# State-space loop of an eight-layer kernel: a quarter of the input products go to GpSimd, two steps ahead

## The chip, the cores and the metric

The kernel runs on 8 cores of one Trainium2 chip. Each core computes two of the sixteen sequences, and no data passes between the cores. The metric is the device time of the slowest core, in microseconds (us), the median over several runs. The five engines are TensorE (PE in the profile, its weight loads PEld), VectorE (DVE), ScalarE (ACT), GpSimd (POOL) and SyncE (SP). Each works through a queue of its own in order, and the queues wait for one another through semaphores.

## The reference, cut to what matters

Eight layers follow one another (attention or a state-space block, then a feed-forward block, four times), each with a residual and a layer normalisation. The change lies in the fifth, the state-space block, in its scan over time:

```
A = -exp(A_log)                                   # [256, 16]
def step(h, inp):                                 # over 256 times, h is [256 channels, 16 states]
    d_t, B_t, C_t, x_t = inp
    dA = exp(d_t[..., None] * A)
    h = dA * h + (d_t * x_t)[..., None] * B_t[:, None, :]
    y = einsum('bdn,bn->bd', h, C_t)
    return (h, y)
...
y = ys + D * xt
y = y * silu(z)
return einsum('bld,md->blm', y, out_proj_w)
```

Here d is the step size delta, x the convolved input, and B and C are projections of x that are the same for all channels.

## The kernel before, in words

`Program.build` runs the layers one after the other, with a barrier of all engines between them. The state-space layer is `selective_scan` (tiles `m_...` in the profile). A core holds its two sequences of 256 times as 512 columns. The 256 channels are two halves of 128 partitions, and there are 16 states, so the scan is a loop of NQ = 32 steps; step q has state n = q // 2 and half k = q % 2. Each step works on tiles of 128x512:

- decay (ScalarE, L1581): `dA[q]` = exp(a * delta), written to one of two PSUM banks (RA = 2), so it waits until scan q - 2 has ended.
- input product (VectorE, L1687, function `inputs`): `dbu[q]` = dx * B(n), where B(n) is a PSUM bank; into one of three buffers (RD = 3).
- scan (VectorE, L1697): the recurrence over time, from `dA[q]` and `dbu[q]` to `h[q]` (RH = 4 buffers).
- readout product (GpSimd, L1543): `hc[q]` = h * C(n), where C(n) has been copied from PSUM to SBUF (`cs`, two buffers) by ScalarE (L1587), once per state, behind the decay of the even step. That copy waits until the readout product of step 2n - 3 is done.
- readout sum (TensorE, L1625): a product with the identity that adds `hc[q]` into a PSUM bank per half. In the profile it is two matmul records.
- broadcast (TensorE, function `broadcast`, L1611 for B and L1614 for C): a product with a selector that writes row n of B (or C) on all 128 partitions of a bank; two banks for each. On TensorE's queue, `broadcast(n + 2)` stands behind the readout sum of step 2n - 1 and ahead of that of step 2n.

VectorE's queue runs one input product ahead of the scan: input(q + 1), scan(q), input(q + 2), scan(q + 1), and so on. GpSimd's holds only the readout products, and ScalarE's the decays and the copies of C. Behind the loop VectorE gates the result, TensorE projects it, and `Tail` normalises it.

Of the kernel before, what the change touches and what calls it, by code (L numbers as in the profile page):

```python
# [12 lines left out]
ALU = mybir.AluOpType  # L13
# [3 lines left out]
P = 128  # L17
# [100 lines left out]
class Program:  # L118
# [1349 lines left out]
    def selective_scan(self, sb):  # L1468
# [3 lines left out]
        NST, KCONV, NCH = 16, 4, 2  # L1472
        NB = NTOK
        NQ = NST * NCH
        RA, RD, RH, RC = 2, 3, 4, 3
        DT = slice(64, 96)

        def sem(name):
# [28 lines left out]
        def main():  # L1507
            sz, xt, delta, dx, cv = (sb(n, [P, NCH, NB]) for n in ("sz", "xt", "delta", "dx", "cv"))
            bc, bc_hi, dbl = sb("bc", [64, NB], F32R), sb("bc_hi", [64, NB], F32R), sb("dbl", [P, NB])
            ab, en, rl, one, lw = (sb(n, [P, NCH, NB]) for n in ("abs", "en", "relu", "one", "log"))  # L1510
            dbu, h, hc, cs = (sb(n, [P, k, NB]) for n, k in (("dbu", RD), ("h", RH), ("hc", RC), ("cs", 2)))
            y = sb("gated", [P, NCH, NB])
            bX, bZ, bDBL, bDP, bB, bC, bY = (4, 7), (5, 6), 0, (4, 7), (0, 1), (2, 3), (5, 6)
            tail = [Tail(self, sb, s, ps[bank][:, 0:T], ps[bank][:, T:2 * T]) for s, bank in zip(range(S), (7, 4))]
            dA = [ps[bank][:] for bank in bDP]

            def after_first(t):

# [7 lines left out]
            b_ps, c_ps, c_kept = sem("b_broadcast"), sem("c_broadcast"), sem("c_kept")  # L1526
            dA_done, dbu_done, h_done, hc_done, sum_done = (sem("decay_ready"), sem("input_ready"), sem("state_ready"),
                                                           sem("readout_ready"), sem("readout_summed"))
            one_done, sp_step, delta_done = sem("one_plus_exp"), sem("softplus_step"), sem("softplus_done")
            y_done, chain, a_exp, a_neg = sem("gated_ready"), sem("dve_chain"), sem("a_exp"), sem("a_negated")  # L1530

# [3 lines left out]
            def gpsimd(pool, ahead):  # L1535
                ahead(pool)
                for q in range(NQ):
                    n = q // NCH
                    pool.wait_ge(h_done, q + 1)
                    pool.wait_ge(c_kept, n + 1)  # L1540
                    if q >= RC:
                        pool.wait_ge(sum_done, q - RC + 1)
                    pool.tensor_tensor(hc[:, q % RC, :], h[:, q % RH, :], cs[:, n % 2, :], ALU.mult).then_inc(hc_done, 1)  # L1543
                for s in range(S):
                    tail[s].pool(pool)

            def scalar(act, ahead):
                for k in range(NCH):
                    act.wait_ge(xz_ps, NCH + k + 1)
                    act.activation(sz[:, k, :], ps[bZ[k]][:], ACT.Silu).then_inc(sz_done, 1)  # L1550
                for k in range(NCH):
                    act.wait_ge(conv_done, k + 1)
                    act.activation(xt[:, k, :], cv[:, k, :], ACT.Silu, bias=cvec[:, k, 0:1]).then_inc(xt_done, 1)
                act.wait_ge(dbl_ps, 1)
                act.activation(dbl[DT, :], ps[bDBL][DT, :], ACT.Copy).then_inc(dt_kept, 1)
                act.activation(bc[0:32, :], ps[bDBL][0:32, :], ACT.Copy)
                act.activation(bc_hi[32:64, :], ps[bDBL][32:64, :], ACT.Copy).then_inc(bc_kept, 1)
                act.activation(am[:, 0, :], a_log[:, 0, :], ACT.Exp)
                ahead(act)

                for k in range(NCH):
                    act.wait_ge(dp_ps, k + 1)
                    act.activation(ab[:, k, :], ps[bDP[k]][:], ACT.Abs, bias=cvec[:, k, 1:2]).then_inc(ab_done, 1)
                for k in range(NCH):
                    act.wait_ge(ab_done, k + 1)
                    act.activation(en[:, k, :], ab[:, k, :], ACT.Exp, scale=-1.0).then_inc(en_done, 1)
                for k in range(NCH):
                    act.activation(rl[:, k, :], ps[bDP[k]][:], ACT.Relu, bias=cvec[:, k, 1:2]).then_inc(rl_done, 1)
                for k in range(NCH):
                    act.wait_ge(en_done, k + 1)  # L1570
                    act.activation(lw[:, k, :], en[:, k, :], ACT.Ln, bias=1.0).then_inc(lw_done, 1)

                act.activation(am[:, 1, :], a_log[:, 1, :], ACT.Exp).then_inc(a_exp, 1)
                act.wait_ge(a_neg, 1)
                for q in range(NQ):
                    n, k = divmod(q, NCH)
                    if q < NCH:
                        act.wait_ge(dx_done, k + 1)
                    if q >= RA:
                        act.wait_ge(h_done, q - RA + 1)  # L1580
                    act.activation(after_first(dA[q % RA]), after_first(delta[:, k, :]), ACT.Exp,  # L1581
                                   scale=am[:, k, n:n + 1]).then_inc(dA_done, 1)
                    if k == 0:
                        act.wait_ge(c_ps, n + 1)
                        if n >= 2:
                            act.wait_ge(hc_done, 2 * n - 2)
                        act.activation(cs[:, n % 2, :], ps[bC[n % 2]][:], ACT.Copy).then_inc(c_kept, 1)  # L1587
                for s in range(S):
                    tail[s].act(act)

            def tensor(pe, ahead):
                for bank, k in ((bX[0], 0), (bX[1], 1), (bZ[0], 2), (bZ[1], 3)):
                    s = slice(k * P, (k + 1) * P)
                    mm3(nc, ps[bank][:], wh[:, s], wl[:, s], self.XH[:], self.XL[:]).then_inc(xz_ps, 1)
                ahead(pe)
                for k in range(NCH):
                    pe.wait_ge(xt_done, k + 1)
                    m = nc.tensor.matmul(ps[bDBL][:], xp_w[:, k, :], xt[:, k, :], start=(k == 0), stop=(k == NCH - 1))
                m.then_inc(dbl_ps, 1)
                pe.wait_ge(dt_kept, 1)  # L1600
                for k in range(NCH):
                    nc.tensor.matmul(ps[bDP[k]][:], dt_w[DT, k * P:(k + 1) * P], dbl[DT, :], start=True,
                                     stop=True).then_inc(dp_ps, 1)
                pe.wait_ge(bc_low, 1)

                def broadcast(n):
                    if n >= 2:
                        pe.wait_ge(dbu_done, 2 * n - 2)
                    elif n == 1:
                        pe.wait_ge(bc_kept, 1)  # L1610
                    nc.tensor.matmul(ps[bB[n % 2]][:], sel[:, n * P:(n + 1) * P], bc[:], start=True, stop=True).then_inc(b_ps, 1)  # L1611
                    if n >= 2:
                        pe.wait_ge(c_kept, n - 1)
                    nc.tensor.matmul(ps[bC[n % 2]][:], sel[:, (NST + n) * P:(NST + n + 1) * P], bc[:], start=True,  # L1614
                                     stop=True).then_inc(c_ps, 1)

                broadcast(0)
                broadcast(1)
                pe.wait_ge(sz_done, NCH)
                for q in range(NQ):  # L1620
                    n, k = divmod(q, NCH)
                    if k == 0 and n + 2 < NST:
                        broadcast(n + 2)
                    pe.wait_ge(hc_done, q + 1)
                    nc.tensor.matmul(ps[bY[k]][:], self.idF[:], hc[:, q % RC, :], start=(n == 0),  # L1625
                                     stop=(n == NST - 1)).then_inc(sum_done, 1)
                for s in range(S):
                    pe.wait_ge(y_done, s + 1)
                    for t in range(KC):
                        for k in range(NCH):  # L1630
                            m = nc.tensor.matmul(tail[s].out_ps[:, t * P:(t + 1) * P],
                                                 y[:, k, s * T + t * P:s * T + (t + 1) * P], out_w[:, k, :],
                                                 start=(k == 0), stop=(k == NCH - 1))
                    m.then_inc(tail[s].y_ps, 1)
                for s in range(S):
                    tail[s].pe(pe)

            def vector(dve, ahead):
# [48 lines left out]
                    v.tensor_tensor(dbu[:, q % RD, :], dx[:, k, :], ps[bB[n % 2]][:], ALU.mult).then_inc(dbu_done, 1)  # L1687

                inputs(0)
                for q in range(NQ):  # L1690
                    if q + 1 < NQ:
                        inputs(q + 1)
                    dve.wait_ge(dbu_done, q + 1)
                    dve.wait_ge(dA_done, q + 1)
                    if q >= RH:
                        dve.wait_ge(hc_done, q - RH + 1)
                    v.tensor_tensor_scan(h[:, q % RH, :], dA[q % RA], dbu[:, q % RD, :], 0.0, ALU.mult, ALU.add).then_inc(h_done, 1)  # L1697
# [590 lines left out]
```

## Time and profile before

| | |
|---|---|
| median of 3 runs | 611.55 us (611.44 to 627.95) |
| the profiled execution, its own time | 612.27 us |
| its span on the slowest core (core 2) | 610.5 us |
| spans of the 8 cores | 601.6 to 610.5 us |
| the scan loop on core 2, first input product to last readout sum | 388.3 to 445.0 us |
| VectorE busy over the span | 459.2 us (75%) |

A profile shows one execution, and the rows are those of its slowest core. Times in a row are microseconds from the start of the span. "PEclk" is the share of full speed that TensorE's clock was granted: 1.00 is 2.4 GHz, 0.50 is 1.2 GHz. In a timeline row, what stands in brackets is the idle time of the engine ahead of the instruction and what ended it.

### The profile page before, as it was taken

To read this page: it belongs to the slowest core of one execution; us is meant where nothing else is said; L and a number is where in the kernel's file an instruction comes from. 1 tells how busy PE (TensorE), PEld (TensorE's weight loads), DVE (VectorE), ACT (ScalarE), POOL (GpSimd) and SP (SyncE) were. 2 spreads that over 40 slices of the span, in tenths; PEclk is the share of its full clock that TensorE was granted. 3 is DMA by queue.
4 is the path that set the end of the run, shared out by engine and by line. 5 is a ranking of instruction groups with operands and counts; after the bars stand their busy time and mean duration, and the time that the engine had idled before them with its cause. 6 is when DMAs were issued, how large, how long until landed. Compare 5 with 4: busy or idle time off the path is not lost. (4 is left out here: it accounts for less than half of the span.)

```text
span 610.5 us, 5982 instructions; the slowest of 8 cores (601.6 to 610.5 us)
## 1 busy us (share of the span) xinstructions
PE 413.7 (68%) x1804; PEld 297.1 (49%) x1804; DVE 459.2 (75%) x807; ACT 273.0 (45%) x480; POOL 235.8 (39%) x200
## 2 busy tenths in 40 slices
PE   4100277871689999864999958498758989766533
PEld 4000144441578999854777733132236656554323
DVE  3999937456668787544878856999957999957684
ACT  3500034431467686622777625755505656321320
POOL 2759301335233443231245423377721455222120
PEclk9555557877669999977899986589986989876565
DMA  6800011003000000002123023000003220000000
GB/s 162 265 0 0 1 34 36 0 1 107 1 0 1 2 2 1 1 19 69 36 69 114 18 52 121 2 0 1 0 0 109 69 91 1 0 2 0 0 0 18
DMA packets 10728, 21.41 MB, mean 35 GB/s; under 512 B 3044, under 2 KB 5448, under 8 KB 10632
## 3 DMA queue, kind: packets, MB, share of 16 engines
q1 hardware_dynamic: 10376, 19.20, 9.8%
q0 software_dynamic: 320, 1.84, 1.3%
q8 instruction: 14, 0.23, 0.1%
q14 instruction: 18, 0.15, 0.1%
HBM read 20.77 MB, written 0.26 MB: 34 GB/s over the span
## 5 line engine op out<-in xcount | busy, mean ns | idle before, releaser
L942 DVE TENSOR_TENSOR f_hl<-bank,f_hh 128x512 fp32r<-128x512 f32 x92 | 63.1, 689 | 3.5 <-ACT f_hh L702 1.0
L648 POOL TENSOR_TENSOR f_w_l<-f_w_in,f_w_h 128x1024 fp32r<-128x1024 f32 (+1 forms) x21 | 43.7, 2082 | 51.6 <-ACT f_w_h L675 51.6
L933 DVE CAST f_hh<-bank 128x512 fp32r<-128x512 f32 x69 | 47.5, 688 | 13.8 <-ACT bank L695 7.5
L661 POOL TENSOR_TENSOR f_acc<-f_acc,f_tmp 128x512 f32<-128x512 f32 x20 | 25.7, 1287 | 70.6 <-DVE f_tmp L894 69.3
L1543 POOL TENSOR_TENSOR m_hc<-m_h,m_cs 128x512 f32<-128x512 f32 x32 | 40.6, 1269 | 25.0 <-DVE m_h L1697 25.0
L60 PE MATMUL bank<-f_hh,f_w_h 128*128 128x512 f32 x92 | 41.9, 455 | 9.2 <-DVE f_hl L942 9.1
L695 ACT ACTIVATE bank<-bank 128x512 f32<-128x512 f32 x52 | 30.4, 584 | 38.0 <-PE bank L62 37.9
L1129 POOL TENSOR_TENSOR a_up_in<-a_up_in 128x256 f32<-128x256 f32 x32 | 23.1, 731 | 57.9 <-DVE a_up_in L1407 57.5
L1625 PE MATMUL bank<-m_hc,idF 128*128 128x512 f32 x64 | 38.5, 698 | 8.6 <-POOL m_hc L1543 8.5
L1697 DVE TENSOR_TENSOR_SCAN m_h<-bank,m_dbu 128x512 f32<-128x512 f32 x32 | 38.8, 1215 | 0.0
L62 PE MATMUL bank<-f_hl,f_w_h 128*128 128x512 f32 x92 | 37.8, 411 | 0.0
L422 PE MATMUL bank<-idF,a_on 128*128 128x128 f32 x4 | 1.4, 448 | 53.7 <-DVE a_on L477 53.7
L61 PE MATMUL bank<-f_hh,f_w_l 128*128 128x512 f32 x92 | 37.7, 410 | 0.0
L695 ACT ACTIVATE bank<-bank,f_b 128x512 f32<-128x512 f32 x40 | 26.3, 659 | 17.0 <-PE bank L62 16.0
L1581 ACT ACTIVATE bank<-m_delta,m_a 128x510 f32<-128x510 f32 x32 | 22.1, 690 | 23.8 <-DVE m_h L1697 23.6
L1304 PE MATMUL bank<-a_va,a_pt 128*128 128x65 f32 x256 | 30.3, 272 | 0.0
L1304 PEld LDWEIGHTS bank<-a_va,a_pt 128*128 128x128 f32 x256 | 30.0, 193 | 0.0
L60 PEld LDWEIGHTS bank<-f_hh,f_w_h 128*128 128x128 f32 x92 | 18.4, 200 | 22.5 <-DVE f_hl L942 13.5
L1421 DVE TENSOR_REDUCE a_negm<-bank 128x2 f32<-128x512 f32 x32 | 22.1, 692 | 9.4 <-PE bank L1270 8.6
L60 PE MATMUL bank<-XH,f_w_h 128*128 128x512 f32 x52 | 24.8, 477 | 5.6 <-POOL f_w_l L648 5.6
L422 PEld LDWEIGHTS bank<-idF,a_on 128*128 128x128 f32 x4 | 0.6, 203 | 54.3 <-DVE a_on L477 54.3
L1407 DVE TENSOR_TENSOR a_up_in<-bank,a_cs 128x512 f32<-128x512 f32 x32 | 21.5, 687 | 6.6 <-PE bank L1242 6.0
(367 smaller groups left out, 1268.5 us busy)
## 6 DMA issues: line engine op xcount, KB each, us to landing
f_w_in<-in_f_w SPq DMA_DIRECT2D x19, 512.0 KB, 4.3
a_up_in<-in_a_up SPq DMA_DIRECT2D x5, 512.0 KB, 5.6
f_w_in<-in_f_w SPq DMA_DIRECT2D x8, 256.0 KB, 4.1
m_sel<-in_m_sel POOLq DMA_DIRECT2D x1, 1024.0 KB, 8.6
f_sel<-in_f_sel POOLq DMA_DIRECT2D x3, 256.0 KB, 7.4
f_w_in<-in_f_w SPq DMA_DIRECT2D x1, 576.0 KB, 5.6
a_cs<-in_a_cs SPq DMA_DIRECT2D x2, 256.0 KB
a_wout<-in_a_wout SPq DMA_DIRECT2D x1, 512.0 KB
```

Of the source, the lines that this page charges most:

```text
L60: nc.tensor.matmul(out, wh, xh, start=start, stop=False)
L61: nc.tensor.matmul(out, wl, xh, start=False, stop=False)
L62: return nc.tensor.matmul(out, wh, xl, start=False, stop=stop)
L648: pool.tensor_tensor(w_l[:, e % WR, :], w_in[:, e % RAW, :], w_h[:, e % WR, :].bitcast(F32), ALU.subtract).then_inc(w_low, 1)
L661: pool.tensor_tensor(acc[:], acc[:], tmp[:, r % 2, :], ALU.add).then_inc(acc_done, 1)
L695: act.activation(hidden, hidden, act_fn, bias=b1[:, k:k + 1] if biases else 0.0).then_inc(h_act, 1)
L933: v.tensor_copy(hh[:, k % HR, :], hidden).then_inc(h_high, 1)
L942: v.tensor_tensor(hl[:, k % HR, :], hidden, hh[:, k % HR, :].bitcast(F32), ALU.subtract).then_inc(h_split, 1)
L1304: m = nc.tensor.matmul(out, pt[:, n % NP, k * T + t * P:k * T + (t + 1) * P], va[:, k, h, :], start=(k == 0), stop=(k == KC - 1))
L1543: pool.tensor_tensor(hc[:, q % RC, :], h[:, q % RH, :], cs[:, n % 2, :], ALU.mult).then_inc(hc_done, 1)
L1625: nc.tensor.matmul(ps[bY[k]][:], self.idF[:], hc[:, q % RC, :], start=(n == 0), stop=(n == NST - 1)).then_inc(sum_done, 1)
L1697: v.tensor_tensor_scan(h[:, q % RH, :], dA[q % RA], dbu[:, q % RD, :], 0.0, ALU.mult, ALU.add).then_inc(h_done, 1)
```

## The change

VectorE now makes three input products of every four, and GpSimd the fourth, that of q = 3, 7, ..., 31 (odd n, half 1). As GpSimd doesn't read B out of PSUM, ScalarE copies B(n) for odd n to a new SBUF tile `bs`, behind the decay and the copy of C of step q = 2, 6, ..., 30. Both engines run two steps ahead of the scan where they ran one ahead (VectorE) or none; `dbu` gets a fourth buffer. The broadcasts keep their place on TensorE's queue and wait, for the reuse of a bank of B, also for that copy.

```diff
-        RA, RD, RH, RC = 2, 3, 4, 3
+        RA, RD, RH, RC = 2, 4, 4, 3
...
+            bs = sb("bs", [P, NB])
...
+            def input_by_pool(q):
+                return q % (2 * NCH) == 2 * NCH - 1
+            def inputs_by_vector(q):
+                return sum(not input_by_pool(n) for n in range(q))
+            def inputs_by_pool(q):
+                return q - inputs_by_vector(q)
...                                                # gpsimd
                 for q in range(NQ):
-                    n = q // NCH
+                    n, ahead_q = q // NCH, q + 2
+                    if ahead_q < NQ and input_by_pool(ahead_q):
+                        pool.wait_ge(b_kept, inputs_by_pool(ahead_q) + 1)
+                        if ahead_q >= RD:
+                            pool.wait_ge(h_done, ahead_q - RD + 1)
+                        pool.tensor_tensor(dbu[:, ahead_q % RD, :], dx[:, ahead_q % NCH, :], bs[:], ALU.mult).then_inc(dbu_pool, 1)
                     pool.wait_ge(h_done, q + 1)
...                                                # scalar, behind the decay and the copy of C
+                    by_pool = q + 1
+                    if k == 0 and input_by_pool(by_pool):
+                        act.wait_ge(dbu_done, inputs_by_vector(by_pool))
+                        if inputs_by_pool(by_pool):
+                            act.wait_ge(dbu_pool, inputs_by_pool(by_pool))
+                        act.activation(bs[:], ps[bB[n % 2]][:], ACT.Copy).then_inc(b_kept, 1)
...                                                # tensor, broadcast(n)
-                        pe.wait_ge(dbu_done, 2 * n - 2)
+                        pe.wait_ge(dbu_done, inputs_by_vector(2 * n - 2))
+                        if inputs_by_pool(2 * n - 2):
+                            pe.wait_ge(b_kept, inputs_by_pool(2 * n - 2))
...                                                # vector
                 inputs(0)
+                inputs(1)
                 for q in range(NQ):
-                    if q + 1 < NQ:
-                        inputs(q + 1)
-                    dve.wait_ge(dbu_done, q + 1)
+                    if q + 2 < NQ and not input_by_pool(q + 2):
+                        inputs(q + 2)
+                    if input_by_pool(q):
+                        dve.wait_ge(dbu_pool, inputs_by_pool(q + 1))
+                    else:
+                        dve.wait_ge(dbu_done, inputs_by_vector(q + 1))
                     dve.wait_ge(dA_done, q + 1)
```

## Rows read from the trace of the kernel before

**Rows 1.** The page's first line: span and instructions.
```profile
span 610.5 us, 5982 instructions; the slowest of 8 cores (601.6 to 610.5 us)
```

**Rows 2.** Busy time by stretch, early and late in the loop (then PEclk, DMA, GB/s).
```profile
390.00:400.00 10.00, 8.74 (x12) 2.94 (x11) 10.00 (x13) 5.66 (x9) 6.98 (x6) 0.50 0.01 2
430.00:440.00 10.00, 8.15 (x18) 2.37 (x16) 10.00 (x13) 5.41 (x10) 7.34 (x7) 1.00 0.00 0
```

**Rows 3.** Groups of instructions, 388 to 444 us: count, busy us, mean ns, idle before.
```profile
L1543 POOL TENSOR_TENSOR m_hc<-m_h,m_cs 128x512 f32<-128x512 f32 x32 | 40.6, 1269 | 25.0 <-DVE m_h L1697 25.0
L1697 DVE TENSOR_TENSOR_SCAN m_h<-bank,m_dbu 128x512 f32<-128x512 f32 x32 | 38.8, 1215 | 0.0
...
L1581 ACT ACTIVATE bank<-m_delta,m_a 128x510 f32<-128x510 f32 x32 | 22.1, 690 | 23.8 <-DVE m_h L1697 23.6 <-DVE m_a L1678 0.3
L1687 DVE TENSOR_TENSOR m_dbu<-m_dx,bank 128x512 f32<-128x512 f32 x32 | 21.1, 663 | 0.3 <-PE bank L1611 0.3
...
L1587 ACT ACTIVATE m_cs<-bank 128x512 f32<-128x512 f32 x16 | 9.2, 578 | 0.0
```

**Rows 4.** Waits, 404 to 440 us: us in total, times, longest us.
```profile
POOL m_hc L1543 <- DVE m_h L1697: 10.1, 22, 0.8
```

**Rows 5.** Timeline, 408.7 to 415 us: two steps of the settled loop.
```profile
408.75 1.22 DVE L1697 TENSOR_TENSOR_SCAN m_h<-bank,m_dbu 128x512 f32<-128x512 f32 x1
...
409.89 0.66 DVE L1687 TENSOR_TENSOR m_dbu<-m_dx,bank 128x512 f32<-128x512 f32 x1
...
410.05 1.26 POOL L1543 TENSOR_TENSOR m_hc<-m_h,m_cs 128x512 f32<-128x512 f32 x1 [0.44 <-DVE m_h L1697]
410.47 1.22 DVE L1697 TENSOR_TENSOR_SCAN m_h<-bank,m_dbu 128x512 f32<-128x512 f32 x1
...
411.37 1.12 PE L1625 MATMUL bank<-m_hc,idF 128*128 128x512 f32 x2 [0.57 <-POOL m_hc L1543]
...
411.71 0.69 ACT L1581 ACTIVATE bank<-m_delta,m_a 128x510 f32<-128x510 f32 x1 [1.02 <-DVE m_h L1697]
...
412.34 0.58 ACT L1587 ACTIVATE m_cs<-bank 128x512 f32<-128x512 f32 x1
...
412.42 0.50 PE L1611 MATMUL bank<-m_bc,m_sel 64*128 64x512 f32 x1
```

**Rows 6.** Timeline, 438 to 470 us: the last two scans and readout products.
```profile
441.29 2.33 DVE L1697 TENSOR_TENSOR_SCAN m_h<-bank,m_dbu 128x512 f32<-128x512 f32 x2
...
442.58 2.48 POOL L1543 TENSOR_TENSOR m_hc<-m_h,m_cs 128x512 f32<-128x512 f32 x2 [0.45 <-DVE m_h L1697]
```

**Rows 7.** Timeline, 386 to 402 us: the loop's first steps, TensorE's clock low.
```profile
388.36 0.58 ACT L1587 ACTIVATE m_cs<-bank 128x512 f32<-128x512 f32 x1
388.83 0.68 ACT L1581 ACTIVATE bank<-m_delta,m_a 128x510 f32<-128x510 f32 x1
...
395.90 0.79 PE L1611 MATMUL bank<-m_bc,m_sel 64*128 64x512 f32 x1
...
397.05 3.78 PE L1625 MATMUL bank<-m_hc,idF 128*128 128x512 f32 x4
...
400.76 0.50 PE L1611 MATMUL bank<-m_bc,m_sel 64*128 64x512 f32 x1
```

**Rows 8.** Timeline of DVE, 386 to 402 us: the loop's only wait for B.
```profile
401.30 0.69 DVE L1687 TENSOR_TENSOR m_dbu<-m_dx,bank 128x512 f32<-128x512 f32 x1 [0.29 <-PE bank L1611]
401.90 1.22 DVE L1697 TENSOR_TENSOR_SCAN m_h<-bank,m_dbu 128x512 f32<-128x512 f32 x1
```

**Rows 9.** Timeline of an earlier layer: GpSimd follows a ScalarE result.
```profile
334.31 1.05 ACT L675 ACTIVATE f_w_h<-f_w_in 128x1024 fp32r<-128x1024 f32 x1
...
335.43 2.40 POOL L648 TENSOR_TENSOR f_w_l<-f_w_in,f_w_h 128x1024 fp32r<-128x1024 f32 x1 [0.30 <-ACT f_w_h L675]
```

**Rows 10.** Busy time by stretch, as rows 2, where TensorE's clock falls.
```profile
111.00:116.00 5.00, 4.31 (x14) 2.38 (x14) 2.97 (x5) 2.69 (x5) 1.78 (x3) 1.00 0.00 0
116.00:121.00 5.00, 3.98 (x9) 2.50 (x10) 0.59 (x2) 1.18 (x2) 0.97 (x1) 0.66 0.00 0
370.00:373.00 3.00, 1.68 (x5) 0.41 (x3) 2.90 (x5) 1.48 (x3) 0.00 (x0) 1.00 1.08 332
373.00:376.00 3.00, 1.97 (x2) 0.50 (x2) 2.63 (x4) 0.72 (x1) 2.08 (x1) 0.56 0.19 55
```

More of the change, by code:

```diff
@@ L1528, in main @@
                                                            sem("readout_ready"), sem("readout_summed"))
+            b_kept, dbu_pool = sem("b_kept"), sem("input_by_pool")
             one_done, sp_step, delta_done = sem("one_plus_exp"), sem("softplus_step"), sem("softplus_done")
```

## The prediction, made before the changed kernel was run

> **What bounds the kernel now.** I read four views, from the coarse to the fine. The page's first line gives the span, 610.5 us on the slowest core [rows 1]; the profiled execution took 612.27 us, 1.8 us more than its span, and 0.7 us more than the median of 611.55 us. The layers are separated by barriers, so the change can only act inside the state-space layer, and there only in the scan loop, 388.3 to 445.0 us. Busy time by stretch shows who sets the pace in it: VectorE is busy 10.00 of 10 us, GpSimd 7.34, ScalarE 5.41, TensorE 8.15 [rows 2]. The groups of instructions agree: scans and input products wait for nothing but 0.3 us in all, and 38.8 and 21.1 us of VectorE fill the loop [rows 3]. The timeline gives the pace: an input product starts 0.58 us ahead of its neighbour scan (409.89 to 410.47), a scan 1.14 us ahead of the next input product (408.75 to 409.89), 1.72 us a step [rows 5], so 6.86 us for a group of four steps and 55 us for 32.
>
> **What the change does to each engine's own work, per group of four steps.** VectorE loses one input product in four and keeps its four scans: two scans without anything between them start about 1.11 us apart (2.33 us for both, less 1.22) [rows 6], so 4 x 1.13 + 3 x 0.58 = 6.26 us, 0.6 us less than now. Over 8 groups that is 4.6 us: all that the change can gain. GpSimd gets a fifth 128x512 product. Its price isn't in the trace as such; the nearest row is the readout product, the same operation with two SBUF operands and the same size, 1269 ns [rows 3] and 1.21 us apart back to back (2.48 less 1.27) [rows 6], and I take that. Five make 6.1 to 6.3 us, as much as VectorE's 6.26: GpSimd, which waited 10.1 us for scans in 36 [rows 4], has no slack left. ScalarE gets a copy of B per group, by the nearest row 578 ns [rows 3], beside 4 x 0.69 + 2 x 0.58 us: 4.5 of 6.26 us, room enough as a sum. The fourth buffer and the added wait counts cost nothing where they are met. VectorE's start changes: one more input product ahead of the first scan, 0.58 us.
>
> Do the added GpSimd products slow VectorE down? The rows say no: all 32 readout products ran beside a VectorE without a gap, at 1.27 us, and VectorE's own stayed at 663 and 1215 ns [rows 2, 3]. The Trainium skill, page "Perfetto Trace Analysis", section "Optimizing Scalar/DVE Operations", warns that VectorE and GpSimd share an SBUF read port, so that moving work between them might not help. By that rule, at worst, each moved product would hold VectorE for its 1.27 us and give the whole gain back; VectorE would then need 6.26 + 1.27 = 7.53 us a group. The page "SBUF — State Buffer", section "SBUF: two separate sides", narrows it to VectorE instructions with two SBUF inputs or in a two-port mode, while each here has one input in PSUM; the trace agrees with this narrower rule.
>
> **Where the new order makes VectorE wait.** What decides is not the sums but a ring of waits. VectorE now asks for input(2n + 4), the first that needs `broadcast(n + 2)`, one step earlier, and that broadcast still stands on TensorE's queue behind the readout sum of step 2n - 1, which waits for GpSimd.
>
> Now: readout product 1.30 us after its scan (408.75 to 410.05), sum 1.32 later (411.37), broadcast of B 1.05 later (412.42) [rows 5], input product 0.54 later (400.76 to 401.30) [rows 7, 8]. So B is there 4.21 us after scan(2n - 1) starts. It is wanted after four scans and three input products, 6.3: 2.1 us of slack. After the change it is wanted after three scans and two or one input products: 4.6 us for 2n - 1 = 1, 5, 9, ... and 4.0 us for 3, 7, ... Even with GpSimd on time the slack is 0.4 and -0.2 us.
>
> GpSimd isn't on time. For step 5 (and 1, 9, ..., 29) its queue holds input(7) ahead of the readout product of 5, and input(7) waits for the copy of B(3). On ScalarE that stands behind the decay of step 6, which waits for the end of scan 4. From the start of scan 4:
> - decay of 6: 1.24 (410.47 to 411.71); copy of C: + 0.63 (to 412.34) = 1.87 [rows 5]
> - copy of B: + 0.47 (388.36 to 388.83, a copy followed by the next ScalarE instruction) [rows 7] = 2.34, ended at 2.92
> - input(7) on GpSimd: 0.07 behind the end of ScalarE's (335.36 to 335.43) [rows 9] = 2.99
> - readout product of 5: + 1.21 [rows 6] = 4.20; without input(7) it would have started at 2.4
> - its sum: + 1.32 = 5.52; `broadcast(5)`: + 1.05 = 6.57 [rows 5]
> - input(10) on VectorE: + 0.54 = 7.11; scan 8, which stands behind it: + 0.60 (401.30 to 401.90) [rows 8] = 7.71
>
> So scan 8 starts 7.71 us after scan 4, scan 12 as much after that: the ring closes on itself, and buffers don't help. VectorE has 6.26 us of work in it and waits 1.45 us for B ahead of input(6), (10), ..., (30). Against 6.86 us now, that is 0.85 us more per group, 6.8 us for eight, and 0.6 us for the start: 7.4 us. Behind the last group the effect is the same: GpSimd still holds readout products 29 to 31 when the last scan is done, so this isn't hidden by the end. Nothing in the layer's tail overlaps with it.
>
> **TensorE's clock in the ring.** The loop begins at a granted clock of 0.50, and it is 1.00 from about 400.7 us on [rows 2, 7]. At 0.50 a sum takes 1.89 us (3.78 for two), and the broadcast 0.79 where it takes 0.50 at 1.00 [rows 7]. Today that cost a single wait of 0.29 us, since nothing waited for TensorE. In the ring the first group pays (1.89 - 1.05) + 0.29 = 1.1 us, less the 0.3: + 0.8. Then the clock may be lost again: TensorE's busy share in the loop, 8.15 of 10, becomes 8.15 x 6.86 / 7.71 = 7.3 of 10, with one gap of nearly 2 us in each group ahead of the sum of 5, 9, .... In other layers the clock fell from 1.00 behind stretches with 1.68 of 3 us, and once with 4.31 of 5 us and a gap after it [rows 10]. One or two groups that fall to 0.50 pay 1.1 us each; I count one, rounded to 0.8 for the part that may already be covered. Bounds: none of it (0), or all groups at 0.50, where TensorE itself needs 4.86 us for two steps (395.90 to 400.76) [rows 7], 9.7 for four, 2.0 us over the ring, 16 us for eight. The first is nearer, as a saturated TensorE got its clock back within this loop.
>
> Sum: 7.4 + 0.8 + 0.8 = 9.0 us. The profiled execution would go from 612.27 to 621.3, the median from 611.55 to 620.5. The uncertain links (nine of them, each read to 0.05 us) make +-0.3 us a group, +-2.4 us in all.
>
> **The rivals.**
> 1. *The ring holds, and TensorE's clock is lost again and again.* For: the longer gap and the share of 7.3 of 10. Against: at 0.50 TensorE is busy without a gap and so wins the clock back. Half the groups at TensorE's own 9.7 us: 7.4 + 0.8 + 4 x 2.0 = 16 us, 628 us; in between from 624. The Trainium skill, page "TensorE: Matmul & The Clock Gate", section "HAM oscillation — how this bites in real kernels", describes such a loop whose waits throttle TensorE anew each time; the stretches named above show such falls in this kernel.
> 2. *B comes in time, VectorE gets its saving: the other side.* Mechanism: VectorE stays the bound at 6.26 us a group; its place is the wait ahead of input(6), (10), .... It decides once the readout product of 5 starts at most 0.4 us behind its scan, which needs the copy of B some 1.5 us earlier than I have it, or a fifth GpSimd product of next to nothing. Gain 4.6 us less 0.6 us for the start: 4.0 us, 607.5 us. Against: each link is an order in the code with a row beside it.
> 3. *A shorter ring.* If GpSimd's wait for the copy or a link on TensorE is shorter by 0.5 to 0.8 us in sum, a group takes 7.0 us: + 2 us with the clock's part, 612 to 616 us.
> 4. *The change doesn't do what it says*: VectorE's product isn't dropped or GpSimd's takes far longer than a readout product. The code drops it; a price of 2 us instead of 1.27 would add 0.75 us a group to the ring, 626 to 627 us.
>
> **How the numbers follow.** My forecast (617.5 to 623.8) 0.57; clock lost repeatedly 0.21; faster 0.06; shorter ring 0.11; dearer GpSimd 0.05. A measurement of this kernel tells about 2% from no change: 599.3 to 623.8 us. Of the cases only rivals 1 and 4 end above, so slower by over 2% gets 0.25; faster by over 2% would need 12 us where 4.6 are to be had, 0.01; within 2% 0.74. The range of 8 in 10 leaves out the faster rival and part of the long tail: 614 to 628 us.
>
> **What the changed profile would show.** VectorE waits of about 1.5 us, ended by the broadcast of B, ahead of every fourth group's input(6), (10), ..., seven or eight times, 10 to 12 us in sum; scan 4 to scan 8 at 7.7 us; GpSimd's input product at 1.27 us, starting 3.0 us after scan 4g; a gap of about 0.5 us ahead of it that the copy of B ends; TensorE's longest gap, near 2 us, ahead of the sums of 5, 9, .... If VectorE has no gap, I am wrong in the ring and rival 2 holds. If the waits are there but longer, and PEclk shows 0.50 in the middle of the loop, rival 1 holds. I would be wrong in another way if another layer moved by more than 1 us.

## The result, and the profile after

The changed kernel takes 622.98 us in the median, 611.5 us before: slower by a factor of 1.0183, 95% interval 1.0157 to 1.0210, or 11.2 us. The slowdown is clear of noise; whether it is over or under 2% is not, as the interval reaches to both sides. In some executions the cores of one die run at a lower clock and take longer, and ratios and intervals, here and below, leave these out, while medians include them. A second timing, made with the later experiments, gave 1.0204 (1.0151 to 1.0256). The forecast was 620.5 us.

The page of the profiled execution (slowest core now core 7, span 619.6 us, against [rows 1]):

```profile
span 619.6 us, 6009 instructions; the slowest of 8 cores (610.6 to 619.6 us)
```

Busy time by stretch in the loop, which now runs from 386.9 to 459.0 us; the columns are those of [rows 2]: PE, PEld, DVE, ACT, POOL, then PEclk, DMA share, GB/s.

```profile
410.00:420.00 10.00, 8.16 (x11) 2.77 (x12) 6.09 (x7) 5.07 (x9) 7.19 (x6) 0.67 0.00 0
420.00:430.00 10.00, 7.47 (x17) 2.24 (x16) 9.59 (x11) 4.99 (x9) 8.01 (x8) 0.99 0.00 0
430.00:440.00 10.00, 7.73 (x15) 2.60 (x16) 6.66 (x8) 5.20 (x9) 8.43 (x7) 0.87 0.00 1
```

VectorE had no gap before [rows 2]; now it is busy 6.1 to 9.6 of 10 us. No engine has taken its place as the bound of the whole loop: GpSimd is at 7.2 to 8.4, TensorE at 7.5 to 8.2. That is what a ring of waits would look like. The second thing to see is the last column but two: TensorE's clock, 1.00 in the late loop before, is lost again and again.

The groups of instructions from 387 to 457 us, which answer to [rows 3]:

```profile
L1562 POOL TENSOR_TENSOR m_hc<-m_h,m_cs 128x512 f32<-128x512 f32 x32 | 40.1, 1265 | 25.3 <-DVE m_h L1728 25.3
L1728 DVE TENSOR_TENSOR_SCAN m_h<-bank,m_dbu 128x512 f32<-128x512 f32 x32 | 38.0, 1210 | 0.9 <-POOL m_dbu L1557 0.9
...
L1714 DVE TENSOR_TENSOR m_dbu<-m_dx,bank 128x512 f32<-128x512 f32 x24 | 16.0, 673 | 15.5 <-PE bank L1638 15.4
...
L1557 POOL TENSOR_TENSOR m_dbu<-m_dx,m_bs 128x512 f32<-128x512 f32 x8 | 10.1, 1265 | 3.6 <-ACT m_bs L1612 3.6
...
L1612 ACT ACTIVATE m_bs<-bank 128x512 f32<-128x512 f32 x8 | 4.7, 587 | 0.0
```

VectorE did drop eight input products (24 for 32), 5.1 us of busy time, and now waits 15.4 us for the broadcast of B, where it waited 0.3. The new work costs what the nearest rows said: 1265 ns on GpSimd, 587 ns on ScalarE. VectorE's own instructions are as long as before: 1210 ns for 1215, and 673 for 663.

One group of four steps with the clock at 1.00, from the timeline, scan 16 to scan 20. Each row from the second on starts with a link of the ring; of the GpSimd row with three instructions (x3) the first is the readout product of step 17:

```profile
424.27 2.33 DVE L1728 TENSOR_TENSOR_SCAN m_h<-bank,m_dbu 128x512 f32<-128x512 f32 x2
...
425.52 0.69 ACT L1600 ACTIVATE bank<-m_delta,m_a 128x510 f32<-128x510 f32 x1 [1.02 <-DVE m_h L1728]
426.15 0.58 ACT L1606 ACTIVATE m_cs<-bank 128x512 f32<-128x512 f32 x1
...
426.63 0.59 ACT L1612 ACTIVATE m_bs<-bank 128x512 f32<-128x512 f32 x1
...
427.29 1.27 POOL L1557 TENSOR_TENSOR m_dbu<-m_dx,m_bs 128x512 f32<-128x512 f32 x1 [0.46 <-ACT m_bs L1612]
...
428.51 3.73 POOL L1562 TENSOR_TENSOR m_hc<-m_h,m_cs 128x512 f32<-128x512 f32 x3
...
429.84 1.12 PE L1652 MATMUL bank<-m_hc,idF 128*128 128x512 f32 x2 [1.82 <-POOL m_hc L1562]
...
430.89 0.49 PE L1638 MATMUL bank<-m_bc,m_sel 64*128 64x512 f32 x1
...
431.42 0.69 DVE L1714 TENSOR_TENSOR m_dbu<-m_dx,bank 128x512 f32<-128x512 f32 x1 [1.12 <-PE bank L1638]
...
432.03 1.22 DVE L1728 TENSOR_TENSOR_SCAN m_h<-bank,m_dbu 128x512 f32<-128x512 f32 x1
```

From 424.27 to 432.03 are 7.76 us; the prediction's list gave 7.71, and no single link in it is off by more than 0.01 us. VectorE's wait of 1.12 us at 431.42 is the largest in this group; there is one more, of 0.16 us, for the other broadcast of B. On core 7 the large wait is 1.1 to 1.5 us where the clock is up, and up to 2.6 us at the low clock. The last row below is another wait, that of the last scan for GpSimd's last input product:

```profile
397.12 0.69 DVE L1714 TENSOR_TENSOR m_dbu<-m_dx,bank 128x512 f32<-128x512 f32 x1 [2.64 <-PE bank L1638]
...
401.98 0.69 DVE L1714 TENSOR_TENSOR m_dbu<-m_dx,bank 128x512 f32<-128x512 f32 x1 [1.92 <-PE bank L1638]
...
440.42 0.69 DVE L1714 TENSOR_TENSOR m_dbu<-m_dx,bank 128x512 f32<-128x512 f32 x1 [2.64 <-PE bank L1638]
...
453.20 1.22 DVE L1728 TENSOR_TENSOR_SCAN m_h<-bank,m_dbu 128x512 f32<-128x512 f32 x1 [0.87 <-POOL m_dbu L1557]
```

At the low clock it is no longer the ring alone that sets the pace. TensorE then works without a gap, and needs 4.87 us for two steps (414.55 to 419.42), 9.7 for four:

```profile
414.55 0.79 PE L1638 MATMUL bank<-m_bc,m_sel 64*128 64x512 f32 x1
...
415.70 3.78 PE L1652 MATMUL bank<-m_hc,idF 128*128 128x512 f32 x4
419.42 0.79 PE L1638 MATMUL bank<-m_bc,m_sel 64*128 64x512 f32 x1
```

The table below is worked out from such timelines of all eight cores. Its groups are the times from scan 4g to scan 4g + 4 for g = 0 to 6, on one or two cores of each kernel. Its last two columns are means over the eight cores: from the first scan to the last, and the loop (first input product to the first gating behind the last readout sum). The experiments are compared by these means, because the slowest core's time also holds what other layers do on it.

```
kernel (core)              groups of four steps, us              mean:  scans   loop
before (0)                 6.85 6.85 6.85 6.85 6.85 6.85 6.85          52.8    57.9
before (2)                 6.85 7.25 6.85 6.85 6.85 6.85 6.85
changed (7)                9.00 9.67 8.59 8.28 7.76 8.99 7.86          63.7    70.9
changed (1)                9.00 7.83 9.00 7.95 9.00 7.99 8.93
```

Before the change the second group took 7.2 to 7.5 us on five of the eight cores, while the clock was still low. The loop is longer by 13.0 us. The mean of the eight spans went from 604.4 to 614.6 us; of the 2.8 us by which this is less, 1.0 lies in the next layer (84.4 to 83.4 us), 0.5 behind the loop in the same layer, and the rest in small amounts in the others.

### The profile page after: what moved, and what is told of

Its sections match the earlier page's. It is cut to its first block and busy times, and to the rows that moved or that the text cites. A ratio compares the mean times of both kernels' runs of the same rounds, so it can differ in the third digit from the quotient of the medians.

```text
span 619.6 us, 6009 instructions; the slowest of 8 cores (610.6 to 619.6 us)
## 1 busy us (share of the span) xinstructions
PE 418.8 (68%) x1804; PEld 296.5 (48%) x1804; DVE 453.4 (73%) x799; ACT 276.4 (45%) x488; POOL 245.2 (40%) x208
## 5 line engine op out<-in xcount | busy, mean ns | idle before, releaser
L933 DVE CAST f_hh<-bank 128x512 fp32r<-128x512 f32 x69 | 47.4, 687 | 15.4 <-ACT bank L695 10.0
L1652 PE MATMUL bank<-m_hc,idF 128*128 128x512 f32 x64 | 46.0, 834 | 13.0 <-POOL m_hc L1562 12.9
L1562 POOL TENSOR_TENSOR m_hc<-m_h,m_cs 128x512 f32<-128x512 f32 x32 | 40.1, 1265 | 25.3 <-DVE m_h L1728 25.3
L1728 DVE TENSOR_TENSOR_SCAN m_h<-bank,m_dbu 128x512 f32<-128x512 f32 x32 | 38.0, 1210 | 0.9 <-POOL m_dbu L1557 0.9
L1652 PEld LDWEIGHTS bank<-m_hc,idF 128*128 128x128 f32 x64 | 13.4, 243 | 36.1 <-POOL m_hc L1562 28.0
L1714 DVE TENSOR_TENSOR m_dbu<-m_dx,bank 128x512 f32<-128x512 f32 x24 | 16.0, 673 | 15.5 <-PE bank L1638 15.4
```

Of the source, the lines that this page charges most:

```text
L933: v.tensor_copy(hh[:, k % HR, :], hidden).then_inc(h_high, 1)
```

## The experiments

The rival to the ring of waits was that GpSimd, or the port that it may share with VectorE, is overloaded: five products a group instead of four. The first four experiments leave GpSimd's work as it is, or take it away, and change only orders.

**1. The broadcast ahead of the readout sum.** One move on TensorE's queue.

```diff
                 for q in range(NQ):
                     n, k = divmod(q, NCH)
-                    if k == 0 and n + 2 < NST:
-                        broadcast(n + 2)
+                    if q == 0:
+                        broadcast(2)
+                    if k == 1 and n + 3 < NST:
+                        broadcast(n + 3)
                     pe.wait_ge(hc_done, q + 1)
```

> The changed kernel with one move on TensorE's queue: each broadcast (from that of state 3 on) stands ahead of the readout sum of the odd step it stood behind; no instruction is added or dropped. Ring of waits: the link from GpSimd's late readout product to VectorE's input product is gone, VectorE is the bound again at about 6.3 us a group of four steps, no waits of VectorE for B once the clock is up, loop shorter than before the change by 2 to 4 us: 607 to 610 us. Rival, GpSimd is overloaded (five products a group) or slows VectorE through a shared port: order on TensorE doesn't matter, 620 to 623 us, groups stay above 7.7 us.

608.85 us, ratio to before 0.9981 (0.9962 to 1.0001). Mean loop 57.2 us, 13.8 us under the changed kernel's and 0.7 us under before; groups of 6.25 us but for one of 8.0 to 8.15 while the clock was low, and on two of the eight cores two more of 7.45. Busy time on the slowest core, same columns:

```profile
410.00:420.00 10.00, 8.63 (x19) 3.04 (x20) 10.00 (x12) 6.63 (x12) 9.94 (x9) 1.00 0.00 0
```

VectorE is without a gap again, and GpSimd does its five products a group beside it at 9.94 of 10 us. The overload rival falls: the same products, with another order on a third engine, cost nothing. The two engines are now level, as their sums (6.26 and 6.1 us) said. Of the 13.8 us a part is the ring's and a part is the clock's, as the clock now holds on six of the cores; experiments 5 to 7 take the two apart.

On the two cores with groups of 7.45 us the clock was lost three times, though there the longest gap of TensorE is 1.2 us (core 2):

```profile
398.56 3.51 PE L1654 MATMUL bank<-m_hc,idF 128*128 128x512 f32 x4 [1.17 <-POOL m_hc L1562]
...
402.66 0.69 DVE L1716 TENSOR_TENSOR m_dbu<-m_dx,bank 128x512 f32<-128x512 f32 x1 [1.09 <-PE bank L1638]
```

**2. VectorE one step ahead.**

```diff
                 inputs(0)
-                inputs(1)
                 for q in range(NQ):
-                    if q + 2 < NQ and not input_by_pool(q + 2):
-                        inputs(q + 2)
+                    if q + 1 < NQ and not input_by_pool(q + 1):
+                        inputs(q + 1)
```

> The changed kernel, but VectorE makes its input products one step ahead as before the change; GpSimd keeps its eighth products, two ahead. Ring of waits: the broadcast is wanted one step later again, 6.3 us or little more a group, 607 to 611 us. Rival, GpSimd's load or the shared port: unchanged, 620 to 623 us.

609.56 us, ratio 0.9982 (0.9952 to 1.0011); mean loop 58.4 us, most groups at 6.25 us. While the clock was low VectorE still waited for B: the second group took 8.8 to 9.3 us, and one or two later ones 7.4 on seven cores. On core 0 TensorE had no gap in the second group, at 4.86 us for two steps, so there it is TensorE's own pace and not the ring. At the full clock the ring is gone, so the early demand is a necessary part of the cost.

**3. All input products on VectorE, two steps ahead.**

```diff
-                return q % (2 * NCH) == 2 * NCH - 1
+                return False
```

> The changed kernel with all input products on VectorE, two steps ahead, four buffers, no copy of B. Ring of waits: with a GpSimd that is on time B comes 4.2 us after the scan of 2n-1 starts and is wanted after 5.1 us, so no waits once TensorE's clock is up; 6.86 us a group, plus 0.6 us at the start and up to 1.2 us of waits while the clock is low: 612 to 613.5 us. Rival, the earlier demand alone is the cost: waits of VectorE in every group and over 618 us.

611.48 us, a little under the expected range, ratio 1.0013 (0.9986 to 1.0040); mean loop 58.9 us, 1.0 us over before; groups of 6.85 us behind the first one, or on two cores the first two. The early demand alone doesn't stall VectorE once the clock is up: GpSimd's lateness is the other necessary part. The 1.0 us are waits in the first groups (7.6 to 7.8 us, then 8.3 on the two cores). The input product ahead of the first scan costs nothing in the end: what it adds there, 0.6 us, the last three scans give back (3.96 us for 4.56).

**4. GpSimd's input product behind its readout product.** In GpSimd's loop, the block with the input product of q + 2 is moved behind the readout product of q.

```diff
                 for q in range(NQ):
-                    if ahead_q < NQ and input_by_pool(ahead_q):
...
                     pool.tensor_tensor(hc[:, q % RC, :], h[:, q % RH, :], cs[:, n % 2, :], ALU.mult).then_inc(hc_done, 1)
+                    if ahead_q < NQ and input_by_pool(ahead_q):
...
```

> The changed kernel with GpSimd's input product behind the readout product of the same step of its loop, not ahead of it. Ring of waits: the readout product of 5 starts on time (2.4 us after scan 4, not 4.2), B comes in time or nearly, but the input product of 7 is ready 0.4 to 0.5 us late for scan 7: about 6.8 us a group, 611 to 614 us. Rival, GpSimd's load: it has the same instructions, so 620 to 623 us.

612.89 us, ratio 1.0034 (1.0014 to 1.0055), so still a little slower than before; mean loop 59.5 us, groups of 6.78 us with the clock up. The timeline of VectorE has both remaining waits. Both are under 0.2 us, where 0.4 to 0.5 us was expected of the second:

```profile
407.34 0.69 DVE L1714 TENSOR_TENSOR m_dbu<-m_dx,bank 128x512 f32<-128x512 f32 x1 [0.17 <-PE bank L1638]
407.95 1.22 DVE L1728 TENSOR_TENSOR_SCAN m_h<-bank,m_dbu 128x512 f32<-128x512 f32 x1
...
409.91 1.22 DVE L1728 TENSOR_TENSOR_SCAN m_h<-bank,m_dbu 128x512 f32<-128x512 f32 x1 [0.16 <-POOL m_dbu L1562]
```

The first is the 0.2 us by which B comes late, behind step 3, 7, ..., even with GpSimd on time. A wait also costs the overlap with the instruction before it: from scan to scan are 1.96 us here (407.95 to 409.91), where 1.72 was the step of the settled loop before [rows 5], so a wait of 0.16 us takes 0.24. So the place of one product on GpSimd's queue was worth 11.4 us of loop (70.9 to 59.5, again with the clock's part), most of what the change lost.

**5. The copy of B taken once.** This kernel leaves out the copies of B(3), B(5), ..., B(15), so seven of GpSimd's input products use B(1), and the result is wrong; only the time is of use. TensorE's wait for the copy, ahead of the reuse of a bank of B, goes with the copies.

```diff
...                                                # gpsimd
-                        pool.wait_ge(b_kept, inputs_by_pool(ahead_q) + 1)
+                        pool.wait_ge(b_kept, 1)
...                                                # scalar
-                    if k == 0 and input_by_pool(by_pool):
+                    if by_pool == 3:
...                                                # tensor, broadcast(n)
-                            pe.wait_ge(b_kept, inputs_by_pool(2 * n - 2))
+                            pe.wait_ge(b_kept, 1)
```

> The changed kernel, with the copy of B taken once (for state 1) and not for states 3, 5, ..., 15, so that GpSimd's seven later input products use a stale B; nothing else is left out. Ring of waits: GpSimd's input product of 7 starts 2.5 us after scan 4 (right behind the readout product of 4) and not 3.0, so a group is 0.5 us shorter, 7.2 us with TensorE's clock up; loop from first to last scan 3 to 5 us shorter than the changed kernel's mean of 63.7 us: 59 to 61 us, 617 to 620 us. Rival, the ring doesn't pass through ScalarE: loop and time as the changed kernel's, 621 to 623 us.

618.44 us, ratio 1.0131 (1.0093 to 1.0169); scans 60.1 us, loop 67.2 us, shortest groups 7.26 us for 7.75.

**6. The copy of B ahead of the copy of C.** The same link, shortened with nothing left out: the two blocks of ScalarE change places.

```diff
+                    by_pool = q + 1
+                    if k == 0 and input_by_pool(by_pool):
...
+                        act.activation(bs[:], ps[bB[n % 2]][:], ACT.Copy).then_inc(b_kept, 1)
                     if k == 0:
                         act.wait_ge(c_ps, n + 1)
...
```

> The changed kernel with ScalarE's copy of B ahead of its copy of C in the same step; nothing left out. Ring of waits: the copy of B ends 0.5 us sooner (2.4 us after the start of scan 4, not 2.9), so GpSimd's input product starts 2.5 us after it, its wait for the copy is gone, and a group takes 7.2 to 7.3 us with the clock up; first to last scan 59 to 61.5 us against 63.7, 616.5 to 620 us. Rival, ScalarE is no part of the ring, or the later copy of C delays the readout products by as much: 62 us and over, 621 to 623 us.

619.28 us, ratio 1.0128 (1.0078 to 1.0178); scans 59.5 us, loop 66.2 us, shortest groups 7.27 us. Both experiments take half a microsecond off the ring's link through ScalarE and get it back in each group with the clock up, 7.76 to 7.27. The clock is still lost in both. GpSimd's timeline of the second kernel shows the input product directly behind the readout product, its wait for the copy gone:

```profile
413.73 1.28 POOL L1562 TENSOR_TENSOR m_hc<-m_h,m_cs 128x512 f32<-128x512 f32 x1 [1.09 <-DVE m_h L1728]
414.96 1.28 POOL L1557 TENSOR_TENSOR m_dbu<-m_dx,m_bs 128x512 f32<-128x512 f32 x1
```

**7. TensorE's gap filled.** The changed kernel's groups of 7.8 to 9.0 us need a second cause beside the ring. From the third group on, two useless products fill TensorE's longest gap; they only add work.

```diff
+                    if q % (2 * NCH) == 1 and q >= 9 and n + 1 < NST:
+                        pe.wait_ge(c_kept, n + 2)
+                        for _ in range(2):
+                            nc.tensor.matmul(ps[bC[(n + 1) % 2]][:], self.idF[:], xt[:, 0, :], start=True, stop=True)
                     pe.wait_ge(hc_done, q + 1)
```

> The changed kernel with two extra products on TensorE (identity times a fixed tile, into a bank of C that the next broadcast overwrites) ahead of the readout sums of steps 9, 13, ..., 29, in TensorE's longest gap. They can only add work. Clock part of the ring: the granted clock stays at 1.00 behind its first rise, groups go to 7.8 us and the first-to-last-scan time from 63.7 to 60.5 to 62.5 us, 619 to 621.5 us, although TensorE has more to do. Rival, the groups of over 8 us have another cause than the clock: the extra work leaves the time as it is or lengthens it, 622 to 630 us.

625.16 us in the median of four runs (617.81 to 626.97), ratio 1.0214 (1.0148 to 1.0280): against the expectation. In the loop, though, it did what was expected: scans 60.4 us, loop 67.1 us, 3.9 us under the changed kernel's, each group behind the first rise of the clock at 7.76 us. It was therefore timed once more, beside the changed kernel.

> The changed kernel itself once more, on the same chip as the next: about 11 us slower than before, 620 to 623 us; the mean of the eight cores' spans 614 to 617 us.

> The kernel that fills TensorE's gap once more, beside the changed one. Its first try had the shorter loop (60.4 us from first to last scan) and the mean over cores of the spans 2.5 us lower, but in three of four runs one core over 618 us, on which clock losses in other layers fell. If that was chance, the slowest core's time is 2 to 3 us under the changed kernel's on this chip: 618 to 620 us. Rival, the added instructions cost elsewhere: it stays at or above the changed kernel's time again, with the loop as short as before.

The changed kernel: 622.03 us, scans 63.7 and loop 70.9 us. The filled one: 620.49 us, ratio to before 1.0149 (1.0111 to 1.0188) where the changed one has 1.0204 (1.0151 to 1.0256); scans 60.6, loop 67.3 us. The loop's 3.6 us came out alike both times; against the changed kernel's the median of the slowest core was once 2.2 us higher (625.16 to 622.98, not timed side by side) and once 1.5 us lower, side by side, where 2 to 3 us was expected. The intervals overlap, so a gain in the kernel's time isn't shown; the gain in the loop is. The mean span of the eight cores, over the executions timed side by side, is 613.3 us for 615.5. In the first try's profile the slowest core (625.2 us) had lost 4.3 us against its neighbour in an attention layer that ends over 100 us ahead of the loop, in code that both kernels share.

TensorE's timeline (L1654 are the fillers) and busy time on the slowest core of the second try:

```profile
424.45 1.88 PE L1654 MATMUL bank<-m_xt,idF 128*128 128x512 f32 x4
426.43 1.12 PE L1656 MATMUL bank<-m_hc,idF 128*128 128x512 f32 x2
427.48 0.50 PE L1638 MATMUL bank<-m_bc,m_sel 64*128 64x512 f32 x1
```
```profile
420.00:425.00 5.00, 4.54 (x12) 1.78 (x12) 4.74 (x6) 2.33 (x5) 3.46 (x3) 1.00 0.00 0
425.00:430.00 5.00, 4.90 (x12) 1.52 (x10) 3.60 (x5) 1.93 (x4) 3.91 (x5) 1.00 0.00 2
430.00:435.00 5.00, 4.43 (x11) 1.65 (x10) 4.38 (x5) 3.60 (x7) 4.55 (x4) 1.00 0.00 0
435.00:440.00 5.00, 4.55 (x12) 1.78 (x12) 4.22 (x5) 2.68 (x5) 3.46 (x4) 1.00 0.00 0
```

TensorE has 1.9 us more to do in each group, the clock stays at 1.00, and the group is shorter. So the groups of over 7.8 us came from the clock. Behind its first rise the ring alone is left.

**8. Both remedies**, the edits of experiments 1 and 2.

> Both remedies together: the broadcasts ahead of the readout sum of the odd step, and VectorE one step ahead, with GpSimd's products as in the change. Ring of waits: no link left in which VectorE waits, also while the clock is low, and no second input product ahead of the first scan; 6.3 us a group from the start, first to last scan 49.5 to 50.5 us against 52.9 before, and 2.5 to 4 us faster than before the change: 606.5 to 608.5 us. Rival, GpSimd's load: over 610 us.

606.37 us, ratio 0.9927 (0.9894 to 0.9961): 4.1 us faster than before the change, the only version whose interval lies wholly under 1. Scans 48.6 us, a little less than expected, and loop 54.7 us, 3.2 us under before. Groups of 6.25 us from the first on, but for a second one of 6.4 us on five cores and a third one of 7.9 us on two. GpSimd's groups of instructions over the loop, slowest core:

```profile
L1562 POOL TENSOR_TENSOR m_hc<-m_h,m_cs 128x512 f32<-128x512 f32 x32 | 39.8, 1269 | 10.2 <-DVE m_h L1729 9.9 <-PE bank L1654 0.2
L1557 POOL TENSOR_TENSOR m_dbu<-m_dx,m_bs 128x512 f32<-128x512 f32 x8 | 10.1, 1268 | 0.6 <-ACT m_bs L1612 0.4
```

The 9.9 us are the wait for the first scan. From there on GpSimd waits 0.9 us in all, so a quarter of the products can't bring more. It is also what the end waits for: from the start of the last scan to the gating this kernel takes 4.9 us, the one before 3.9.

**9. Control: the early broadcast in the kernel before**, the edit of experiment 1.

> The kernel before with the same move on TensorE's queue as in the first experiment (broadcasts ahead of the readout sum of the odd step). Ring of waits: before the change the broadcasts had 2 us of slack, so nothing moves but the one wait of 0.3 us: same as before, 610 to 612 us. Rival, the early broadcast is a gain by itself: faster by 2 us or more.

610.38 us, ratio 0.9995 (0.9977 to 1.0013), loop 57.6 us. By itself the order brings 0.3 us of the loop, the wait of the second group, and nothing that the kernel's time shows.

## Why the prediction came out as it did

The forecast of 620.5 us was near, and in the direction right; one term of its sum was far too small, and part of that error was made up for by chance.

- *All that the change can gain is 4.6 us.* Right for the scans: with both remedies the time from first to last scan is 4.2 us shorter (52.8 to 48.6), at 6.25 us a group where 6.26 was worked out. The loop gets 3.2 us of it, as GpSimd, now full, finishes later behind the last scan.
- *The price of GpSimd's and ScalarE's new instructions, and no slowing of VectorE.* Right: 1265 and 587 ns, VectorE's at 1210 and 673 ns; the last is longer only by the products behind a wait (0.69 for 0.66). Experiment 1 keeps VectorE at 10.00 of 10 us beside GpSimd at 9.94. So what the page "Perfetto Trace Analysis" of the Trainium skill, section "Optimizing Scalar/DVE Operations", warns of didn't occur here.
- *The ring.* Right in its path and length. 7.71 us was forecast for a group and 7.75 to 7.78 measured wherever the clock held. One link on each of its four engines was moved: TensorE's order (1), VectorE's demand (2), GpSimd's order (4), ScalarE's copy (5 and 6). With the clock up, any one of the first three takes this ring apart, and the fourth shortens it by what the link was said to take. The single wait of 1.45 us for B is in the trace 1.12 and 0.16 us; the rest of the 1.5 us by which 7.76 exceeds 6.25 is overlap that a wait breaks.
- *At the start 0.6 us.* Right: first input product to first scan 1.2 us before, 1.8 after (386.92 to 388.73).
- *TensorE's clock, 0.8 + 0.8 us.* This is the term that was mis-sized. The first group at the low clock was near (8.8 us forecast, 9.0 measured). But "I count one" further group was wrong: the clock fell three times in the loop on each of the cores. Groups with a part at the low clock took 7.8 to 9.7 us, most of them 8.3 to 9.0 or just under 8. Seven groups take 59.4 us (63.7 less the last three scans' 4.3); at 7.76 each they would take 54.3; so the clock costs 5.1 us there, 4.7 net of the 0.3 us that it cost before. In the end of the loop it costs 0.6 us more: from the start of the last scan to the gating are 5.5 us, and 4.9 in experiment 7. That makes 5.3 us, where 1.6 was forecast. Experiment 7 got 3.6 to 3.9 us of it back by keeping TensorE busy.
- *The sum.* 0.6 for the start, 7 x 0.91 = 6.4 for the ring in seven groups and 0.7 in the last group, 7.1 together where 6.8 was forecast, and 5.3 for the clock: 13.0 us in the loop, 9.0 forecast. The measured 11.2 us are less than the loop's 13.0. In the profile the rest of the kernel was shorter by 2.8 us, 1.0 of it in the next layer; why stays open. That the forecast missed the time by only 2.5 us, and not by 4, is luck.
- *Rival 1* (clock lost again and again) was therefore the better description, and its sign, PEclk at 0.50 in the middle of the loop, is there. Its price (16 us, from half the groups at TensorE's own 9.7 us) was too high: the clock came back each time, behind 4.87 us for two steps in which TensorE had no gap, and most groups had only a part at the low clock.
- *The other side*, VectorE bound and 607.5 us, is nearly what experiment 1 made of it (608.85 us). It didn't take the earlier copy of B that the prediction named as its condition, but a broadcast that doesn't stand behind the late sum.
- *Waits that the prediction didn't list:* ScalarE's copy of C waits 3.1 us in all for GpSimd, and the last scan waits 0.87 us for GpSimd's last input product. The second isn't hidden.

## What to carry to other kernels

When work moves to an engine with slack, first lay out its queue: what stands behind the moved instruction, who waits for that, and whether the chain comes back to the engine that was to be relieved. In this case the ring's length, summed link by link from a timeline, told the new period to within 1% (7.71 and 7.76 us), and one link taken out, a matmul issued ahead of another, brought the loop from 70.9 to 57.2 us, just under the 57.9 before. The gain proper took two such moves. Then ask what the new gaps do to TensorE's clock: its loss lengthens the same ring and slows TensorE's own work, and in this loop it cost 5.3 us beside the ring's 6.4 and 0.7.

## What the runs showed of the hardware

The forecast had counted on one loss of TensorE's clock, in a loop in which TensorE is busy 7.5 to 8.2 of 10 us. Before, at 8.15 of 10 in short pieces, it stayed at 1.00 [rows 2]. After, with about the same share but one gap of 1.8 us a group, it fell three times, and more work in the gap held it:

```profile
425.00:430.00 5.00, 3.00 (x7) 1.05 (x8) 4.84 (x6) 3.09 (x6) 4.10 (x5) 1.00 0.00 0
435.00:440.00 5.00, 3.19 (x5) 0.91 (x4) 2.78 (x3) 2.42 (x4) 4.92 (x4) 0.73 0.00 0
440.00:445.00 5.00, 5.00 (x9) 1.57 (x8) 3.08 (x4) 2.27 (x4) 2.22 (x2) 0.59 0.00 0
445.00:450.00 5.00, 4.17 (x10) 1.39 (x10) 5.00 (x6) 1.90 (x3) 4.07 (x4) 1.00 0.00 0
```

These are stretches of the changed kernel, columns as above: in the second TensorE is busy 3.19 of 5 us and the clock goes, in the third 5.00 of 5 while it is low, and in the fourth it is back. What exactly the clock answers to isn't shown. The first stretch has a smaller share, 3.00 of 5 us, and kept the clock. The long gap isn't needed either: two cores of experiment 1 lost the clock with gaps of at most 1.2 us.

The Trainium skill, page "TensorE: Matmul & The Clock Gate", section "HAM oscillation — how this bites in real kernels", describes a clock that is lost again in every tile, for matmuls that wait for DMA. The traces show such a repeated loss with waits for GpSimd, and with shorter ones: behind the first steps of the loop, TensorE's longest gap was 1.8 us.
